# Head attentions without hardware loops, and the inversion of the former group's sums behind the first marking

### Which function is being tuned?

```python
# L0_xattn: 16 heads of width 8 over the 120 context rows; L0_ffn: the same form over the
# sample's own 128 rows, once for each of 8 experts, weighted by the top-2 gates
attn = jnp.einsum('bhqd,bhkd->bhqk', q, k) * scale
attn = jnp.clip(attn, -CLAMP, CLAMP)          # only in L0_xattn
attn = jax.nn.softmax(attn, axis=-1)
x = jnp.einsum('bhqk,bhkd->bqhd', attn, v).reshape(B, Nq, Cq)
return x @ Wo + bo                            # L0_ffn: acc + o * g[..., None]

# L1_xattn: 4 heads; softmax over the 32 largest of 120 scores, mean over the heads
topv, topi = jax.lax.top_k(scores, K_TOP)     # K_TOP = 32
probs = jax.nn.softmax(topv, axis=-1)
attn = jnp.zeros_like(scores).at[bi, hi, ti, topi].set(probs)
attn_mean = attn.mean(axis=1)
c_t = jnp.einsum('btg,bgd->btd', attn_mean, V) * text_mask[..., None]
```

### What does the change do?

Two edits. In `head_attention`, used by both calls, the helper that walks the rounds on each engine is a Python loop now: every round is written out, and each wait waits for a constant. The arithmetic and the order of the instructions on each engine stay. In `sparse_attention`, VectorE's call of `invert` for the former group moves from before the first marking (16 `match_replace` out of PSUM) to behind it, and behind the wait for its end; the wait for the transposes of two groups ago stays before the marking.

```diff
@@ head_attention
         def groups(eng, body):
-            body(0, True, False)
-            with eng.Fori(1, NI - 1) as g:
-                body(g, False, False)
-            body(NI - 1, False, True)
+            for g in range(NI):
+                body(g, g == 0, g == NI - 1)
@@ sparse_attention, VectorE
                         if n == 0:
                             link(dve.tensor_scalar(negmax[:, b, :], tops[:, b, :, 0], -1.0, None, ALU.mult), g)
-                            if g:
-                                invert(g - 1)
                             if g >= 2:
                                 dve.wait_ge(t_ps.sem, t_ps.upto(1, g - 2))
                         dve.memset(pad[:, 8 * b + 2 * n + 1:8 * b + 2 * n + 2], 0.0)
...
                         if n == 0:
                             dve.wait_ge(marked.sem, marked.upto(H, g))
+                            if g:
+                                invert(g - 1)
                         elif n == 3:
                             last.then_inc(searched.sem, 1)
```

### What did one profiled run look like?

The page is one execution under the profiler, slowest core; times in us unless marked ns, Lnnn a source line. Parts: engine busy times, 40 slices in busy tenths (PEclk is TensorE's granted clock), DMA queues, the critical chain, the costliest instruction groups (busy, mean ns, idle before and its releaser), DMA issues. The chain is left out here.

```text
span 7798.4 us, 190407 instructions
## 1 busy us (share of the span) xinstructions
PE 6464.6 (83%) x72996; PEld 4353.3 (56%) x72996; DVE 5396.4 (69%) x12958; ACT 3654.7 (47%) x7743; POOL 1916.5 (25%) x3776
## 2 busy tenths in 40 slices
PE   1886799999999999997566476899997989999692
PEld 0443465555555555565344343477775667777471
DVE  6777576666666666677986538777777768777742
ACT  1333355555555555555443222266665446666320
POOL 0221233333333333332232310000000553000146
PEclk9887799999999999998676687899998999999796
DMA  1000000000000000000000000000001220000132
GB/s 41 1 0 1 18 2 3 2 3 2 2 2 3 2 2 3 3 2 5 1 1 28 21 1 4 12 1 1 1 2 44 71 69 22 1 1 1 61 97 82
DMA packets 92952, 121.25 MB, mean 16 GB/s; under 512 B 16308, under 2 KB 61752, under 8 KB 91800
## 3 DMA queue, kind: packets, MB, share of 16 engines
q1 hardware_dynamic: 74872, 74.60, 3.0%
q0 software_dynamic: 17280, 35.42, 2.0%
HBM read 71.31 MB, written 38.80 MB: 14 GB/s over the span
## 5 line engine op out<-in xcount | busy, mean ns | idle before, releaser
L825 DVE TENSOR_REDUCE ga_max<-ps 128x8 f32<-128x1024 f32 (+1 forms) x1152 | 1348.0, 1212 | 292.1 <-PE ps L623 284.2
L768 ACT ACTIVATE nx_all<-ps 128x1024 f32<-128x1024 f32 (+1 forms) x1152 | 1123.5, 1021 | 615.1 <-PE ps L656 609.4
L844 DVE TENSOR_TENSOR ga_turned<-ps,cols 128x512 bf16<-128x512 bf16 x576 | 398.3, 691 | 611.3 <-PE ps L630 611.3
L623 PE MATMUL ps<-ga_k,nx_all 32*128 32x128 f32 (+1 forms) x18432 | 707.3, 292 | 69.4 <-issue 48.6
L623 PEld LDWEIGHTS ps<-ga_k,nx_all 32*128 32x128 f32 x18432 | 596.9, 194 | 165.8 <-issue 125.3
L645 PE MATMUL ps<-nx_all,ga_k 32*128 32x512 f32 (+1 forms) x4608 | 677.5, 658 | 3.9 <-DVE ga_max L825 3.0
L762 ACT COPY ga_raw<-ps 128x256 f32<-128x256 f32 x576 | 214.6, 373 | 976.9 <-PE ps L685 972.2
L550 POOL TENSOR_TENSOR nx_all<-ga_q,cols 128x512 f32<-128x512 f32 x576 | 587.2, 1041 | 320.2 <-ACT ga_q L775 320.2
L677 PE MATMUL ps<-nx_all,ga_v 128*18 128x128 f32 (+1 forms) x18432 | 647.8, 284 | 6.9 <-ACT nx_all L768 5.2
L1191 DVE TENSOR_REDUCE wa_sums<-wa_p 128x4 f32<-128x480 f32 x512 | 332.3, 649 | 356.1 <-ACT wa_p L1133 356.1
L567 POOL TENSOR_TENSOR ga_parts<-ga_max,ones 128x16 bf16<-128x16 f32 x576 | 128.2, 223 | 1747.8 <-DVE ga_max L825 1474.3
(11 more groups left out here) (470 smaller groups left out, 13231.2 us busy)
## 6 DMA issues: line engine op xcount, KB each, us to landing
answered_in_order<-nx_all SPq DMA_DIRECT2D x39, 256.0 KB, 2.0
cv_h<-conv_rows SPq DMA_DIRECT2D x8, 1024.0 KB, 5.7
kept_rows<-nx_all SPq DMA_DIRECT2D x2, 4096.0 KB, 17.1
answered<-nx_all SPq DMA_DIRECT2D x32, 256.0 KB, 2.0
answered_early<-nx_all SPq DMA_DIRECT2D x28, 256.0 KB, 2.3
wa_w<-in_a_w SPq DMA_DIRECT2D x2, 2048.0 KB
nxT_all<-in_m_w SPq DMA_DIRECT2D x2, 2048.0 KB, 20.0
out<-x_all SPq DMA_DIRECT2D x8, 512.0 KB, 3.2
```

The source lines that it names most:

```text
L623: mm = pe.matmul(k.ps[:, SS + rg, j * nk:(j + 1) * nk], qm[rows, e % 2, j, t * P:(t + 1) * P], k_sb[rows, e % 2, t * nk:(t + 1) * nk], sta ...
L768: act.activation(pT[0:nk, s % 2, 8 * half:8 * half + 8, :].rearrange("p h n -> p (h n)"), k.ps[0:nk, at:at + 2, :].rearrange("p a n -> p ( ...
L825: dve.tensor_reduce(negmax[:, s % 2, 8 * half:8 * half + 8].rearrange("p (a h) -> p a h", a=2), k.ps[:, SS + 2 * half:SS + 2 * half + 2, 0 ...
L844: dve.tensor_tensor(turned[:, s % 2, :, :], bc(k.ps[:, SO, 256:320].bitcast(BF).unsqueeze(1), [P, 4, P]), bc(k.cols[:, 8:12].unsqueeze(2), ...
```

### How long did it take before?

| | |
|---|---|
| time before, median of 3 | 7794.69 us (7776.74 to 7800.94) |
| the profiled execution's own time | 7800.26 us |
| its span | 7798.4 us |
| mean granted clock of TensorE | 0.905 |
| PE / DVE / ACT / POOL busy | 6464.6 / 5396.4 / 3654.7 / 1916.5 us |
| instructions on record, all engines | 190407 |
| instruction queues: packets, moved | 571 and 229 packets, 9.36 and 1.88 MB |

### What was predicted before the run?

The prediction took TensorE to bound the two head attentions. It summed 83 (eight-expert back edges) + 22 (one-expert loop) + 8 (register arithmetic) + 8 (inversion) = 121 us less, so 7674 us, range 7640 to 7712 us.

### What happened to the run time?

New time over old: 0.9877, so faster.

The changed kernel takes 7691.51 us (median of 4, 7687.18 to 7697.77) where the kernel before takes 7785.97 us on the same chip (median of 4): a ratio of 0.9877, 95% interval 0.9857 to 0.9898. That is 94.5 us, 1.2% less. The profiled execution spans 7695.9 us against 7798.4.

The account below looks back on a forecast made before the run.

Parts of the forecast that it names:

- main term: Eight-expert head attention: removing thirteen back edges of 6.4 us each gives 83 us, all on the path.
- 22 us for that of the one-expert attention: One-expert head attention: five more back edges removed, 3 to 6 us put on each, 22 us in all.
- 8 us for the inversion: Top-32 attention: an earlier marking gives about 1.6 us in each of five groups, 8 us in all.
- The step from rounds to edges: Eight-expert attention: loop iterations 174.1 us apart against 167.7 us into and out of the loop, so 6.4 us an edge.
- register arithmetic as an estimate: Register arithmetic behind waits disappears with the loop: 8 us, an estimate.
- Its reason for so little: Register arithmetic put at only 8 us because the handovers in and out of the loop agree within 0.1 us.
- the four starts it used: Eight-expert gate selection: 896.3, 1064.0, 3326.9 and 3494.6 us, giving 167.7 us both into and out of the loop.
- "Every engine turns back together": Eight-expert attention: the reason why all 83 us of the thirteen back edges lie on the path.
- The first half of the step: Top-32 attention: VectorE's 35.6 us of waits for the sums mostly only move; ScalarE's loop doesn't pass through the inversion.
- The second half: Top-32 attention: in five groups exponentials wait for the marking (30.1 us); earlier marking gives about 1.6 us each, 8 in all.
- The way to a slower kernel: Straight code of twenty rounds: fetching stalls each for one more 3.72 us gap, giving 7869 us; chance of slower 0.02.

### Why was the prediction right in its main term and too large in two others?

The prediction said 121 us less, 7674 us (7640 to 7712); measured were 94.5 us less, 7691.51 us. Its terms were 83 + 8 us for the loop of the eight-expert attention, 22 us for that of the one-expert attention and 8 us for the inversion.

**The main cause.** The hardware loop of the eight-expert attention cost 6.1 us at each of its 13 back edges (the jump from the end of a turn to its start) and 0.6 us of register arithmetic in each of its 14 rounds, and writing it out gave back 89.6 us between the two profiled executions, whose spans differ by 102.5 us and the medians by 94.5. At an edge TensorE's branch takes 3.5 us in the median, and an instruction packet of 16 KB is fetched in that time; at the branch that ends the last turn and doesn't jump, it is 83 ns and no packet. Straight code is fetched too, but ahead of its use: no gap between TensorE's matmuls exceeds 0.4 us there. Behind the gap the granted clock is 0.56 for 6.3 us, in which 32 score matmuls take 2.09 us and not 1.17. The slot over the edge takes 11.13 us and the same slot in straight code 4.92. With two rounds in each turn, so six edges and not thirteen, the kernel took 7737.54 us, between the 7691.51 of straight code and the 7791.37 of the loop, and only the rounds that crossed an edge were long (174.0 us against 167.8). With each round in a loop of a single turn, which never jumps, it took 7687.11 us.

**The step from rounds to edges held.** The prediction read the loop's period (174.1 us) against the way into and out of the loop (167.7 us) and took 6.4 us for an edge, 83 us for thirteen. Thirteen measured edges of 6.1 us are 79. It put 8 us on register arithmetic as an estimate, and the rounds inside a two-round turn show 14 x 0.6 = 8 us. Its reason for so little was weak, though: each of the two ways lay partly in loop code, and straight rounds take 167.2 us, not 167.7. Two of the four starts it used, 1064.0 and 3326.9, are also those of the register instruction ahead of the selection. From selection to selection the ways take 167.9 us in and 167.5 us out, so they don't agree within 0.1 us, only in their mean.

**"Every engine turns back together" was only half right.** In turns of 32 slots TensorE and VectorE stall, ScalarE and GpSimd don't. TensorE's stall is in its branch (3.4 to 3.9 us), VectorE's behind a branch of 63 ns (2.8 to 3.1 us until its first instruction), and the other two go on after 0.2 to 0.3 us. TensorE's ends last, and the others need its matmuls, so the sum didn't suffer.

**The one-expert attention was put too high, by how much is not sharp: 22 us predicted, 5 to 19 measured.** With that loop alone put back the kernel took 7702.67 us, a ratio of 0.9884 to the kernel before. Three kernels with it written out took 7683.74 to 7691.51 us, ratios 0.9868 to 0.9877, and the intervals of all overlap. So an edge costs 1 to 4 us, where the prediction took 3 to 6 from one distance of 9.99 us between two transposes over an edge. Nothing like the large loop's stall is behind that distance: TensorE's branch takes at most 0.24 us there (median 0.22 over the six of the kernel before), and no instruction is fetched. It is mostly clock. The slot over an edge took 10.0 us at a granted clock of 0.67 at four of the five edges, and 7.3 us at 1.00 at the fifth; the same slots in straight code took 6.8 to 6.9 us at 1.00. So the jump by itself cost 0.5 us and the clock 2.7. But straight code has low stretches too, in other slots, and a whole round shows less of a difference. One round over an edge in the kernel before, then one in the changed kernel:

```profile
504.91:569.76 64.85, 55.22 (x680) 32.70 (x681) 48.86 (x68) 24.15 (x34) 17.35 (x46) 0.84 0.00 0
```

```profile
384.90:446.40 61.50, 52.17 (x680) 31.04 (x681) 48.76 (x68) 24.16 (x34) 17.36 (x46) 0.89 0.01 1
```

These two are 3.35 us apart, but rounds differ within a kernel: over an edge they took 58.0 us at a clock of 0.97 or 64.9 at 0.84, written out 56.1 to 61.5 us at 1.00 to 0.89 once the first two rounds were past. At 0.97 the two forms are 58.0 and 57.3 us. From its first to its last slot the attention took 480, 492 and 495 us in three profiled executions with the loop, and 460 to 482 us in four written out. What makes the clock fall in one round and not in the next is open.

**The inversion was worth 8 us in the prediction and nothing in the run.** Moved alone it gave a ratio of 1.0001 (0.9991 to 1.001). The first half of the step held: the 35.6 us of VectorE's waits for the sums were not on the path. The written-out kernel with the inversion in its old place keeps 36.7 us of them and is as fast as the whole change (0.9868 against 0.9877). What sets the pace is ScalarE's cycle of sums, marks, GpSimd's product, exponentials, scores and film: in the steady part the inversions stand 34.1 us apart before (4034.27 and 4068.41 us) and after (3766.39 and 3800.53), wherever they are placed. That this cycle holds the group was read from the traces and not isolated in a run of its own. The second half fell, the one by which five groups whose exponentials wait for the marking would gain 1.6 us each. Those waits did shrink, from 30.1 us to 5.7, and nothing came of it. Fifteen of GpSimd's products take 477.5 us from first to last before and 477.6 with the inversion alone moved. The first groups were no slower than the cycle to begin with: their products stood 33.5 to 34.0 us apart, the last nine distances are 34.1 to 34.3. And the exponentials then meet the next limit, GpSimd's product, in 13 groups and not in 10.

VectorE's freed time went in part into a stall of its own. The second operation of the inversion, kernel after:

```profile
3732.55 3.53 DVE L2795 TENSOR_TENSOR sa_rec<-sa_rec,sa_tm 128x16 f32<-128x16 f32 x1
```

and GpSimd's product beside it:

```profile
3731.83 4.23 POOL L2576 TENSOR_TENSOR sa_wk<-sa_wk,sa_sm 128x1920 f32<-128x1920 f32 x1
```

A multiplication of 16 elements a partition, 0.17 us when alone (kernel before), takes 3.53 us and ends with GpSimd's operation (3736.08 and 3736.06). Twelve of the sixteen took 3.5 us. GpSimd then waited for it 12.1 us in 15 groups before its second product, and still the groups stand 34.1 us apart. The Trainium skill, "SBUF — State Buffer", section "SBUF: two separate sides", describes the pair of ports that VectorE and GpSimd share as an exclusive lock that the one who starts first holds for the whole instruction; on VectorE's side it names operations with two inputs in SBUF. The trace agrees: GpSimd started first (3731.83), the two ends are 0.02 us apart, and the reciprocal just before, with one input, took its usual 0.25 us beside the same product.

**The way to a slower kernel** that the prediction named, straight code that has to be fetched anew, did not come. A straight round of the eight-expert attention takes 167.1 to 167.5 us. Both forms of this attention are fetched while they run: within one turn of the loop, from 1225 to 1385 us, 25 instruction packets start. Over the whole kernel the instruction queues moved 9.36 and 1.88 MB before and 9.34 and 1.97 MB after.

### What carries over to other kernels?

When a hardware loop has a long body, compare its period with a written-out round of the same work: the difference, times the back edges, is what writing it out gives, and it can be read before anything is changed. To see the cause, look at two things on each engine: how long its branch takes in the queue records, and how long after it the first instruction of the next turn comes. A look at the instruction queues' packets tells whether the turn is fetched anew. If the code can't be written out whole, fewer and longer turns buy the same in proportion; turns short enough to run without fetching have almost no stall. Don't carry the price of one loop over to a shorter one. And don't count a wait as a gain as long as the other engines have a cycle of the same length that doesn't contain it.

### What did the runs show of the hardware?

- A jump back took TensorE 3.8 us in a turn of 24 slots (one edge), 3.5 us (median) in turns of 32, 3.9 us (median) in turns of 64, and 0.2 us in turns of 8. So the stall doesn't grow in proportion to the turn. A turn of 8 slots holds 680 matmul and 680 weight-load records, one of 24 slots 2040 + 2040, one of 32 slots 2720 + 2720.
- The other engines' branches stayed under 0.1 us in all of them, but their first instruction of the next turn came late in long turns. From branch to first instruction VectorE took 0.3 to 0.4 us in turns of 8 slots, 3.0 in the one of 24, 2.8 to 3.1 in 32 and 2.9 to 3.6 in 64; GpSimd 0.2 to 0.3 us up to 32 slots and 2.5 to 2.8 in 64; ScalarE 0.2 to 0.3 us up to 32 slots and 2.7 to 3.2 in 64.
- The Trainium skill, "Runtime: NRT & Kernel Launch", section "Instruction fetch mechanics", says that prefetch is purely sequential and that a taken branch to a target outside the current window forces a fetch before execution goes on. The traces agree: a 16 KB and an 8 KB instruction packet start within 4 us of each of the 13 jumps of 32-slot turns, and none at the jumps of 8-slot turns.
- The Trainium skill, "Advanced Engine Details and Errata", section "ISA Cache", gives 128 KB on TensorE and 256 instructions to 16 KB; an estimate from these two figures is 2048 instructions. With one record counted as one instruction the traces agree on TensorE: the turn of 1360 matmul and weight-load records doesn't stall, those of 4080 and more do. Where between the two the limit lies no run shows.
- Behind an idle gap of 3.7 us TensorE came back at a granted clock of 0.56 for 6.3 us. Of the 6.2 us that the slot over such an edge is longer, 3.7 are the gap and 2.5 the clock.
- The written-out one-expert attention took 460 to 482 us in four profiled executions of the same code, by how many of its rounds ran at the lower clock.
